# The second layer's gradient from high and low halves, and a scaled difference written into PSUM

**Profiler page.** One profiled execution on the slowest core, in us unless ns is written; L12 is line 12 of the kernel. 1 busy time (PEld: TensorE's weight loads), 2 busy tenths in 40 slices (PEclk: granted clock), 3 DMA queues, 4 the chain that ended last, 5 costly groups with the idle time before them and its releaser, 6 DMA issues.

```text
span 2584.7 us, 45358 instructions
## 1 busy us (share of the span) xinstructions
PE 2486.2 (96%) x15176; PEld 2217.6 (86%) x15176; DVE 1630.1 (63%) x3327; ACT 1716.5 (66%) x3079; POOL 736.4 (28%) x838
## 2 busy tenths in 40 slices
PE   5999999998589999999999999999999999999998
PEld 5999999997478888888888888888888888888887
DVE  6777777776746566565655656566565665656554
ACT  4777777775357666666666667666676666766665
POOL 6888888884411100110110101101110001101100
PEclk8999999999789999999999999999999999999999
DMA  4222333210511101211102121101211102111000
GB/s 151 102 103 105 116 112 115 108 71 34 170 55 33 43 23 33 65 33 51 45 4 63 33 60 38 40 26 33 65 33 49 36 15 64 33 55 35 25 9 9
DMA packets 80798, 148.10 MB, mean 57 GB/s; under 512 B 4758, under 2 KB 73356, under 8 KB 78725
## 3 DMA queue, kind: packets, MB, share of 16 engines
q1 hardware_dynamic: 80332, 145.06, 17.1%
q10 hardware_dynamic: 268, 0.39, 0.0%
HBM read 71.71 MB, written 49.15 MB: 47 GB/s over the span
## 4 chain that ended last, share of the span: by engine, by line
PE 67%; issue 3%; DVE 1%; ACT 1%; POOL 1%; DMA 0%; DVEq 0%; SPq 0%; ACTq 0%; POOLq 0%
PE p L1572 58%; PE p_z L1572 7%; PE p_t L1578 2%; ACT h1s L1339 1%; ACT h2s L1339 1%; DVE h2s L1449 0%; POOL ffn_w L1319 0%; DVE acc L1442 0%; PE p_z L1642 0%; DMA h1f<-in_L_ffn_W_dram 0%; POOL rstd L1302 0%; POOL feat L1313 0%; POOL var_eps L1297 0%; DVE rs L1531 0%; DVE ffn_w L1555 0%
## 5 line engine op out<-in xcount | busy, mean ns | idle before, releaser
L1572 PEld LDWEIGHTS p<-ffn_w,h2s 128*125 128x125 f32 x4608 | 583.0, 186 | 41.4 <-issue 16.3
L1572 PE MATMUL p<-ffn_w,h2s 128*125 128x256 f32 x4608 | 598.3, 282 | 10.3 <-DVE h2s L1449 10.3
L1572 PE MATMUL p<-h1s,ffn_w 128*128 128x500 f32 x2304 | 565.3, 394 | 1.6 <-DVE h1s L1449 1.6
L1572 PE MATMUL p<-xt_use,ffn_w 128*128 128x500 f32 x2304 | 560.6, 392 | 0.0
L1449 DVE TENSOR_TENSOR h2s<-h2f,h2s 128x500 fp32r<-128x500 f32 x384 | 260.7, 681 | 413.6 <-ACT h2s L1339 412.2
L1334 ACT ACTIVATE h2f<-p,bn_shift,bn_scale 128x500 f32<-128x500 f32 x384 | 295.0, 768 | 305.8 <-PE p L1572 305.7
L1572 PEld LDWEIGHTS p<-xt_use,ffn_w 128*128 128x128 f32 x2304 | 426.0, 188 | 80.5
L1572 PEld LDWEIGHTS p<-h1s,ffn_w 128*128 128x128 f32 x2304 | 419.9, 189 | 78.4 <-DVE h1s L1449 2.0
L1449 DVE TENSOR_TENSOR h1s<-h1f,h1s 128x500 fp32r<-128x500 f32 x384 | 260.8, 679 | 211.5 <-ACT h1s L1339 203.6
L1442 DVE SCALAR_TENSOR_TENSOR acc<-p,gate,acc 125x256 f32<-125x256 f32 x768 | 330.0, 475 | 95.6 <-PE p L1572 68.6
L1334 ACT ACTIVATE h1f<-p,bn_shift,bn_scale 128x500 f32<-128x500 f32 x384 | 299.3, 779 | 15.6 <-PE p L1572 15.6
(11 more groups left out here) (229 smaller groups left out, 3598.2 us busy)
## 6 DMA issues: line engine op xcount, KB each, us to landing
xt_dram<-x_t SPq DMA_DIRECT2D x48, 500.0 KB, 3.2
x_t<-xt_dram SPq DMA_DIRECT2D x96, 250.0 KB, 8.0
xt_use<-xt_new SPq DMA_DIRECT2D x24, 1000.0 KB, 10.0
h_dram<-hbuf SPq DMA_DIRECT2D x24, 500.0 KB
res<-h_dram SPq DMA_DIRECT2D x96, 125.0 KB
out_dram<-acc SPq DMA_DIRECT2D x24, 500.0 KB
rows<-in_x_dram SPq DMA_DIRECT2D x7, 1250.0 KB
rows<-in_x_dram SPq DMA_DIRECT2D x8, 1000.0 KB
```

What stands on the lines that cost most here:

```text
L1572: last = mm(dst, left(h, k), right(g, k), start=start and n == 1, stop=stop and n == 3 * KT, skip_group_check=True)
```

**Old kernel.**

- time, median of 3: 2584.79 us (2583.81 to 2588.24)
- the profiled execution's own time: 2586.72 us
- its span: 2584.7 us
- granted TensorE clock, mean: 0.984 of full speed
- busy share of the span: PE / PEld / ACT / DVE / POOL: 96% / 86% / 66% / 63% / 28%

**Task.**

```python
def _lmm(Ws, bs, x):
    for i in range(L):                       # L = 2, D = 256
        x = x + jax.nn.silu(x @ Ws[i] + bs[i])
    return x

def loss_fn(params):
    Ws_, bs_ = params
    preds = _lmm(Ws_, bs_, keys).reshape(-1, D)
    per_tok = jnp.mean((preds - values.reshape(-1, D)) ** 2, axis=-1)
    return jnp.sum(per_tok * alr)
gWs, gbs = jax.grad(loss_fn)((Ws, bs))
nWs = adamw_step(Ws, gWs)                    # p*(1-LR*WD) - LR*g/(sqrt(g*g)+EPS)
nbs = adamw_step(bs, gbs)
retrieved = _lmm(nWs, nbs, queries)
```

**Change tried.** ScalarE writes the scaled difference straight into `p_dx` (two activations), and the `dx` product, which now waits for it, accumulates on top of it; VectorE's addition of the two is gone. `p_dx` is opened once at the start. `x1` and `dz1` each get a high half by ScalarE and a low half by VectorE in SBUF, and `p_g1` is formed from twelve fp32r products a step in place of four fp32 ones. The copy of `x1` is made one step ahead of its use, the copy of `dz1` in the step itself.

```diff
+        x1_s = sb("x1_s", [TOK, 2, 2, 2, D], F32R)
+        dz1_s = sb("dz1_s", [TOK, 2, 2, D], F32R)
-        rdiff = sb("rdiff", [TOK, 2, D])
...
@@ ScalarE @@
                     if s.has(BACK):
                         k = s.slot(BACK, 2)
                         act.wait_ge(diff_ready, s.n(BACK))
+                        nc.scalar.activation(p_dx[0:TOK, 0:D], diff[:, 0, :], ACT.Identity, scale=rate[:, k, 0, :])
+                        nc.scalar.activation(p_dx[0:TOK, D:2 * D], diff[:, 1, :], ACT.Identity,
+                                             scale=rate[:, k, 1, :]).then_inc(rdiff_ready, 1)
+                    if s.has(BACK):
                         if s.has(BACK + 1):
-                            act.wait_ge(back_ready, s.n(BACK + 1))
-                        nc.scalar.activation(rdiff[:, 0, :], diff[:, 0, :], ACT.Identity, scale=rate[:, k, 0, :])
-                        nc.scalar.activation(rdiff[:, 1, :], diff[:, 1, :], ACT.Identity,
-                                             scale=rate[:, k, 1, :]).then_inc(rdiff_ready, 1)
+                            act.wait_ge(g1_added, s.n(BACK + 1))
+                        nc.scalar.copy(dz1_s[:, HI], dz1[0:TOK]).then_inc(dz1h_ready, 1)
...
                         nc.scalar.copy(x1_t[:, :, HI], turned_whole(p_z0)).then_inc(x1th_ready, 1)
+                        if s.has(CUR + 2):
+                            act.wait_ge(g1_added, s.n(CUR + 2))
+                        nc.scalar.copy(x1_s[:, s.slot(CUR, 2), HI], x1[0:TOK, s.slot(CUR, 2)]).then_inc(x1h_ready, 1)
@@ VectorE @@
                     if s.has(BACK):
-                        dve.wait_ge(dx_filled, s.n(BACK))
-                        dve.wait_ge(rdiff_ready, s.n(BACK))
-                        nc.vector.tensor_tensor(pair(p_dx), rdiff[:, :, :], pair(p_dx), ALU.add).then_inc(back_ready, 1)
+                        dve.wait_ge(dz1h_ready, s.n(BACK))
+                        nc.vector.tensor_tensor(dz1_s[:, LO], dz1[0:TOK], dz1_s[:, HI],
+                                                ALU.subtract).then_inc(dz1l_ready, 1)
...
-                        dve.wait_ge(back_ready, s.n(BACK))
+                        dve.wait_ge(dx_filled, s.n(BACK))
...
                     if s.has(STAT):
                         shifts(s)
+                    if s.has(CUR):
+                        k = s.slot(CUR, 2)
+                        dve.wait_ge(x1h_ready, s.n(CUR))
+                        nc.vector.tensor_tensor(x1_s[:, k, LO], x1[0:TOK, k], x1_s[:, k, HI],
+                                                ALU.subtract).then_inc(x1l_ready, 1)
@@ TensorE @@
                     if s.has(BACK):
                         pe.wait_ge(dz1t_ready, s.n(BACK))
-                        layer(p_dx, dz1_t, w_1t).then_inc(dx_filled, 1)
+                        pe.wait_ge(rdiff_ready, s.n(BACK))
+                        layer(p_dx, dz1_t, w_1t, start=False).then_inc(dx_filled, 1)
...
                     if s.has(BACK):
-                        gradient(p_g1, x1[0:TOK, s.slot(BACK, 2)], dz1[0:TOK], first).then_inc(g1_added, 1)
+                        pe.wait_ge(x1l_ready, s.n(BACK))
+                        pe.wait_ge(dz1l_ready, s.n(BACK))
+                        x1_b = x1_s[:, s.slot(BACK, 2)]
+                        for a in range(2):
+                            for m in range(KT):
+                                for h, g in ((HI, HI), (HI, LO), (LO, HI)):
+                                    last = mm(p_g1[:, m * D:(m + 1) * D], x1_b[:, h, a, m * 128:(m + 1) * 128],
+                                              dz1_s[:, g, a, :], start=first and a == 0 and m == 0 and h == g, stop=True,
+                                              skip_group_check=True)
+                        last.then_inc(g1_added, 1)
                     if s.has(CUR):
                         if isinstance(s.b, int) and s.b == 0 and s.t == 0:
                             pe.wait_ge(w_low, Z_PARTS + 2)
+                            open_bank(p_dx)
```

More of the change, by code:

```diff
@@ L270, in gradient_sweep @@
         x1_ready = sem("x1_ready")
+        x1h_ready = sem("x1h_ready")
+        x1l_ready = sem("x1l_ready")
+        dz1h_ready = sem("dz1h_ready")
+        dz1l_ready = sem("dz1l_ready")
         x1t_filled = sem("x1t_filled")
@@ L290, in gradient_sweep @@
         g1_added = sem("g1_added")
-        back_ready = sem("back_ready")
         e0_ready = sem("e0_ready")
@@ L324, in gradient_sweep @@
         Z_PARTS = 5
-        K_TURNED, LR_TURNED, KW0_FILLED, B_FILLED, W1_TURNED, Z1_OPEN, Q_TURNED = 1, 2, 3, 4, 5, 6, 7
+        K_TURNED, LR_TURNED, KW0_FILLED, B_FILLED, W1_TURNED, Z1_OPEN, DX_OPEN, Q_TURNED = range(1, 9)
         TAILS_ZERO, B_SPLIT, B_COPIED = 1, 2, 3
```

**Outcome.** The kernel needs nearly the same time, 0.37% more.

The changed kernel takes 2596.58 us (median of 6, 2594.02 to 2598.10) against 2586.00 us before (median of 6, 2583.81 to 2588.24): a ratio of 1.0037, 95% interval 1.0027 to 1.0047. It is slower by some 10 us, outside the predicted 2578 to 2595 us.

What follows compares the result with a forecast made beforehand. TensorE looked full in the 48 gradient steps, but three products wait on VectorE's low halves, so no gain was counted; 0 to 0.2 us a step, likeliest 0.04, plus 2 us in all, gave 2587 us, range 2578 to 2595.

Steps and rivals of the forecast that it cites:

- added work falls into holes: Gradient sweep: ScalarE's two casts (0.6 us) and VectorE's second subtraction (0.68 us) meet idle time; diff moves 0 to 0.1 us.
- the shorter product gains little by itself: Before z1: TensorE saves 0.1 to 0.2 us a step, but it becomes a wait for x1's low half; no gain counted.
- the case that TensorE's own queue and not the low half holds `z1`: Strongest case for faster, at z1: 0.15 us a step off, 7 us, time 2578 us; chance of faster 0.17.
- the scaled difference costs little: At dx, which now also waits for ScalarE's scaled difference: 0.02 to 0.1 us a step.

Runs made afterwards that it cites:

- the split gradient alone: Against the kernel before: gradient as three products of halves, scaled difference kept in SBUF and added to p_dx by VectorE; 2586.70 us, 0.9995.

**Why the prediction was wrong.**

The main cause: VectorE's new low half of `dz1` runs beside GpSimd's tap product (a product of the blur) and is held up by it, 1.62 us in place of 0.68, and the gradient product that waits for it, and `z1`, the second layer's forward product behind that, start late in every step that has taps. With that one subtraction reading PSUM in place of one of its SBUF inputs (its result is then wrong) and nothing else changed, it took 0.68 us, and the kernel 2584.52 us in place of 2596.58.

- **The step that failed: "added work falls into holes".** The prediction priced each of VectorE's two new subtractions at about 0.68 us, from neighbouring VectorE rows of that size; the one of `dz1` was to take the place of the 0.70 us addition, the one of `x1` to fall into idle time. But those neighbours read one operand from PSUM, and both subtractions read two from SBUF. The one of `x1` took 0.68 us, as priced. The one of `dz1` averaged 1.62 us over the steps with taps, because a GpSimd product that reads SBUF had begun 0.12 to 0.32 us before it; in the five steps without that product it took 0.68 or 0.69 us. The gradient product then started 0.96 us after `x1`'s turn (its transposition by TensorE) and not 0.43, and `z1` after 2.38 us and not 2.08.
- **What that costs.** Of the 0.53 us by which the product starts late, 0.23 us come back because it is shorter (1.42 us from its start to `z1`, against 1.65), which leaves the 0.30 us of `z1`. In the step from one `dx` to the next, 253.06 to 265.55 us, `z1` came 2.34 us after the turn, 0.26 more than before; `z0`, the next pair's first product, followed after 3.69 us, 0.07 less; and `dx` after 5.05 us, 0.05 more. So the step grew by 0.24 us, from 12.25 to 12.49, and the whole sweep by 9.3 us. The weight loads of that step:

```profile
253.06 1.47 PEld L939 LDWEIGHTS p_dx<-w_1t,dz_t 128*125 128x125 f32 x12 [0.27 <-DVE dz_t L343]
...
254.47 0.46 PEld L947 LDWEIGHTS p_z<-eye,x 128*128 128x128 f32 x4
...
256.81 1.50 PEld L939 LDWEIGHTS p_z<-w,x_t 128*125 128x125 f32 x12
...
260.50 1.48 PEld L939 LDWEIGHTS p_z<-w_z,x_t 128*125 128x125 f32 x12 [0.22 <-DVE x_t L343]
```

- **The hint was in the profile of before.** There the same GpSimd addition of 512 elements takes 2.17 us beside VectorE's pooling, which reads two SBUF inputs, and 1.28 us elsewhere. A VectorE instruction of two elements a row takes 0.60 us behind a GpSimd addition and ends with it (267.48 and 267.47), though its shortest record is 0.16 us. The timeline of before:

```profile
259.08 1.22 DVE L697 TENSOR_TENSOR pool<-rows 125x1024 f32<-125x1024 f32 x1
259.27 2.17 POOL L469 TENSOR_TENSOR dz_sum<-dz_sum,dz 125x512 f32<-125x512 f32 x1 [1.61 <-DVE dz L849]
...
266.18 1.29 POOL L495 TENSOR_TENSOR hbuf<-hbuf,tap 125x512 f32<-125x512 f32 x1
...
266.88 0.60 DVE L735 SCALAR_TENSOR_TENSOR shift<-mv,rstd 125x2 f32<-125x2 f32 x1
267.54 1.27 POOL L497 TENSOR_TENSOR hbuf<-hbuf,tap 125x512 f32<-125x512 f32 x1
...
268.77 1.28 POOL L502 TENSOR_TENSOR dz_sum<-dz_sum,dz 125x512 f32<-125x512 f32 x1
```

- **What is known of such a hold-up.** The Trainium skill, "SBUF — State Buffer", section "Who interferes with whom", says that a VectorE instruction with two SBUF inputs contends with a GpSimd instruction that reads SBUF, and that the order of issue decides which of them is blocked. The traces agree both ways. `dz1`'s subtraction began 0.16 us after the tap product and ended 0.55 us after it. `x1`'s subtraction began 0.14 us ahead of a GpSimd addition (271.17 and 271.31) and took its 0.68 us, and the addition took 1.67 us where it takes 1.27 us in the kernel before. The same section of the Trainium skill says that a VectorE instruction with at most one SBUF input, outside the modes that use both ports, does not contend with GpSimd. This agrees too: with one input in PSUM the subtraction took 0.68 us beside the tap product. `x1`'s subtraction and the addition in the changed kernel:

```profile
271.17 0.68 DVE L842 TENSOR_TENSOR x_s<-x,x_s 125x512 fp32r<-125x512 f32 x1
...
271.31 1.67 POOL L501 TENSOR_TENSOR hbuf<-hbuf,tap 125x512 f32<-125x512 f32 x1
```

- **Right in the main: the shorter product gains little by itself.** The prediction said that `z1` waits for `x1`'s turn, cast and low half, 2.08 us, and that a shorter gradient product only uncovers this wait. With the hold-up taken away `z1` started 2.09 us after the turn, with 0.16 us of idle time put down to that low half. A little came off behind it: `z0` followed `z1` after 3.68 us and not 3.76, and the sweep took 578.5 us against 580.7. The kernel then took 0.9991 (0.9981 to 1.0000) of the time before: some 2 us less, at most 5, and not the 7 us that the prediction gave for the case that TensorE's own queue and not the low half holds `z1`.
- **Right: the scaled difference costs little.** The prediction had put 2 us on the new wait of `dx` for it. The idle time before `dx` went from 0.22 us in a step of before to 0.28 us in one of after. With this part alone the gradient sweep took 582.2 us in one build and 580.4 us in another, against 580.7 before; without its first step, which differed by 1.9 us between the two builds, it took 1.1 or 1.2 us more than before in both.
- **The total of that part is another matter.** Alone it made the kernel 2579.32 us, but the gain lies in the block sweep, where nothing was changed: 8.9 us less from the end of the gradient sweep on, in step with a wait of VectorE after each turn of the loop that some builds have and others lack, and behind which TensorE stood for 8.0 us in nine turns of the kernel before and not at all in this one. The kernel before and the whole change both have it (1965.9 and 1966.7 us behind the gradient sweep), so the result above does not rest on it.

**What to carry to other kernels.**

Before moving work to idle time on VectorE, ask what GpSimd does in that same microsecond, and look whether both read their inputs from SBUF: an idle slot of 0.7 us is none if a GpSimd product of 1.3 us has just begun. Compare the mean of one operation with its shortest record and with the same operation elsewhere; a wait of this kind is shown as a longer busy time and not as idle time. When a part of a change is timed alone, compare the traces stage by stage before reading its total, since a new build can shift the time of code that was not touched.

**What the runs showed of the hardware that was not expected.**

- The hold-up counts as busy: the profile lists no wait before the subtraction of 1.68 us, and VectorE's busy share of the span rose from 63% to 66%, a part of it by one subtraction more a step. Even an instruction of two elements a row pays: the mean of the shift, `-mean x rstd` for each token, went from 485 ns to 890 ns (100 to 700 us of either trace).
- In the block sweep's loop VectorE of the changed kernel waited after its turn for about 2.5 us and then 1.3 us for nothing that the profile names, 22.6 and 11.9 us in nine turns, and 18 fills ahead of the loop removed both (2588.07 us, against 2596.58). In the builds with one part of the change only the first wait stood. The scaled difference alone has 18 VectorE instructions fewer than the kernel before; with 18 fills in their place the second wait did not return (2576.11 us), so the number of VectorE's instructions alone does not decide.
- The Trainium skill, "Runtime: NRT & Kernel Launch", section "Instruction fetch mechanics", says that a taken branch can force a fetch of the target's page before execution goes on. The traces fit this in part. From 1000 to 2400 us, nine turns of the loop, the kernel before and the changed one each list 45 DMA packets of 8 KB of the kind "instruction" in queue 14; the changed kernel with the fills, which has neither wait, lists none. Of the three of them between 1030 and 1037 us of the kernel before, one begins at about 1031.6 us, inside VectorE's first wait (1031.18 to 1033.65), and one at about 1034.1 us, just ahead of its second (1034.53 to 1035.78). But the scaled difference alone lists 45 as well and has the first wait only, the split gradient alone lists 90, and no trace says which engine a packet is for: what decides on the waits stays open.
